# The seam between a selective scan's input stage and the scan: loads, a product buffer, waits and zeroing rearranged (one core)

## The chip, the cores and the metric

The kernel runs on one core of one Trainium2 chip. Its five engines are TensorE (PE), VectorE (DVE), ScalarE (ACT), GpSimd (POOL) and SyncE (SP, which here issues nearly all DMAs). Each engine runs its own list of instructions in order, and the lists meet only at semaphores and at barriers of all engines. The metric is the time of the whole kernel on the device in microseconds; the profile shows one execution, instruction by instruction.

## What is computed

The kernel is a stack of blocks on 8 sequences of 1024 tokens, 256 wide: a mixture of experts, causal attention, a second mixture, a channel mix, a Mamba block and a last channel mix. The change lies inside the Mamba block alone:

```python
xz = jnp.einsum('bld,ed->bel', h, in_proj_w)          # h: layer norm of x
u, z = jnp.split(xz, 2, axis=1)                       # 512 channels each
uc = _silu(causal_conv4(u) + conv_b)
dt, Bm, Cm = jnp.split(jnp.einsum('bdl,ed->ble', uc, x_proj_w), [64, 80], axis=-1)
delta = jax.nn.softplus(jnp.einsum('blr,dr->bdl', dt, dt_proj_w) + dt_proj_b)
# for every channel d and state n, along the 1024 steps:
state = exp(delta * A) * state + delta * uc * Bm
y[d] = sum over n of state * Cm                       # then y + uc * D, * silu(z), out_proj
```

## The kernel before

Three stages follow one another: `mamba_inputs` (L1810, names beginning `s1_`, printed as `s_`), `mamba_scan` (L2304, `s2_`) and `mamba_mix` (L2616). Tiles named `n_...` are allocated above the first two and live through both (`early`, L3048). At the end of each stage every engine reaches the end of its list, POOL clears the stage's semaphores, and a barrier of all engines follows (`Pool_.clear`, L72).

**The input stage** walks over 8 sequences b. For each, PE projects u and z, DVE makes the convolution, ACT the silu, PE x_dbl and the projection of dt for four groups j of 128 channels; ACT takes absolute value, exponential and logarithm, DVE the positive part, and the helper `deltas` (L1901) adds them to delta (`dl`, 128x1024) and multiplies with uc to the product delta*uc (`du`, three buffers). POOL does this for sequence b-1 while b is under way. For the last sequence, b = 7, DVE does all four (L2225). SP then stores dl to `dd` and du to `dud` in DRAM (its own `deltas`, L1922), each store 512 KB. With n = 4b + j, the product of row n stands in buffer n % 3, so the last one, n = 31, waits for the store of n = 28 (L1909).

**What the scan needs from the start** is fetched by the input stage in its last round: `dlt0`, the deltas of sequence 0, rows 0 to 127, in four loads of 512 KB (each to 32 partitions, L1970); `ct`, the weights C of sequence 0, in 16 loads of 128 KB (L1975), into the place where the deltas of the even sequences stood, so SP waits for the stores of those first (L1968); `duT0`, the turned products; and `diag`, matrices with the values of B on the diagonal, eleven groups of which are made ahead (`FIRST`, L1807) by DVE: five, then four, then the last two behind the last products (L2227). At the end SP waits until all stores have landed (L1984 to L1990); then comes the barrier.

**The scan** has 64 units for each sequence. In a unit ACT makes exp(delta*A) into one of four `hs`, PE makes the other factor in PSUM (`psB`, L2509, 32 matmuls), DVE scans along the tokens (L2585), POOL multiplies with ct into one of eight `hc` (L2611), and for every four units PE sums the hc into `psY` (`sums`, L2514). So that the first sums find numbers, DVE and POOL first fill all eight hc with zeros (L2571, L2595), and PE makes a zero psY from hc0 to hc3 (L2563). PE waits for all eight fills before that; ACT waits for a count that POOL gives after its five.

```python
L2559                pe.wait_ge(weighed, WEIGHED0)
L2560                pe.wait_ge(zeroed, 2 * NB - ZERO)
L2594                for k in range(ZERO):
L2595                    pool.memset(hc[k][:, :], 0.0).then_inc(weighed, 1)
L2597                pool.sem_inc(weighed, WEIGHED0 - ZERO)
```

The order on each engine is written by hand; nothing plans it.

## Time and profile before

| | us |
|---|---|
| median of 3 runs | 4509.47 (4507.01 to 4516.43) |
| the profiled execution | 4504.26 |
| its span in the profile | 4502.5 |
| first scan of the scan stage starts | 2896.0 |
| last scan starts | 4126.8 |

Over the whole span PE is busy 87%, DVE 67%, ACT 52%, POOL 52%; the engines stand out in different stages. Times below are microseconds from the start of the span. A row of the timeline gives start, duration, engine, source line, operation, output and inputs, how many, and in brackets how long the engine had been idle and what ended that. An engine's name with a q (SPq, PEq, POOLq) is its sequencer; a DMA row there is the issue of the transfer, not the transfer.

### The profile page before, as it was taken

The numbers are of one execution on the slowest core, as the hardware profiler recorded it, in microseconds if no ns is written. First come the engines' busy times: TensorE is split into PE (matmuls) and PEld (weight loads), VectorE is DVE, ScalarE is ACT, GpSimd is POOL, SyncE is SP. The second block draws the span as 40 slices with busy tenths as digits, with TensorE's granted clock in tenths as the row PEclk, the third lists the DMA queues.
The fourth block names the chain that finished last, engine by engine and source line by source line (L and its number), as shares of the span: only waits on it lengthen the run. The fifth ranks groups of instructions, "written<-read, shape, count | busy, mean of one in ns | idle before, by whom it ended". The sixth has DMA issues, their size and how long they took to land. (4 is left out here: it accounts for less than half of the span.)

```text
span 4502.5 us, 137363 instructions
## 1 busy us (share of the span) xinstructions
PE 3907.9 (87%) x58832; PEld 2625.7 (58%) x58832; DVE 3023.0 (67%) x5407; ACT 2321.2 (52%) x3853; POOL 2357.5 (52%) x1533
## 2 busy tenths in 40 slices
PE   4599788999999996379979799699999999997799
PEld 2366454344444444256657444488888788886577
DVE  6411255888888876631146576699899899997575
ACT  2121133676777772121235477667777777773233
POOL 1154434222222224034423255499999999998454
PEclk7799898999999998689989899899999999998899
DMA  7333367655666646333332376633333343343662
GB/s 222 109 55 50 86 221 220 91 96 94 98 98 98 98 83 228 95 92 50 51 87 66 140 283 247 195 96 94 103 102 92 98 104 97 98 106 106 238 227 75
DMA packets 339237, 550.36 MB, mean 122 GB/s; under 512 B 55440, under 2 KB 238768, under 8 KB 338608
## 3 DMA queue, kind: packets, MB, share of 16 engines
q1 hardware_dynamic: 285120, 467.27, 38.9%
q0 software_dynamic: 24576, 34.10, 4.7%
q10 hardware_dynamic: 28912, 40.02, 2.5%
q8 instruction: 468, 7.67, 0.8%
q14 instruction: 161, 1.32, 0.1%
HBM read 335.49 MB, written 212.32 MB: 122 GB/s over the span
## 5 line engine op out<-in xcount | busy, mean ns | idle before, releaser
L2611 POOL TENSOR_TENSOR s_hc<-s_hs,n_ct 128x1024 f32<-128x1024 f32 x512 | 1201.8, 2401 | 43.0 <-DVE s_hs L2585 42.6
L2585 DVE TENSOR_TENSOR_SCAN s_hs<-s_hs,s_psB 128x1024 f32<-128x1024 f32 x512 | 1132.3, 2269 | 107.9 <-PE s_psB L2509 88.9
L1380 DVE CUSTOM_DVE_ANT_0 a_masked<-a_psM,k_later 128x1024 f32<-128x1024 f32 (+7 forms) x1024 | 721.1, 750 | 129.2 <-PE a_psM L1439 113.9
L1362 ACT ACTIVATE a_wt<-a_psE 128x512 f32<-128x512 f32 (+1 forms) x1216 | 625.7, 578 | 253.8 <-PE a_psE L1470 249.0
L1341 POOL TENSOR_SCALAR_AFFINE_SELECT a_wt<-a_wt 128x512 f32<-128x512 f32 x256 | 163.2, 637 | 669.1 <-ACT a_wt L1362 669.1
L2509 PE MATMUL s_psB<-n_diag,n_duT 128*32 128x128 f32 x16384 | 488.3, 275 | 28.5 <-issue 20.7
L2509 PEld LDWEIGHTS s_psB<-n_diag,n_duT 128*32 128x32 f32 x16384 | 466.2, 111 | 71.7 <-issue 54.7
L2509 PEld LDWEIGHTS s_psB<-n_diag,s_duT 128*32 128x32 f32 x16384 | 457.6, 110 | 59.5 <-issue 51.7
L2509 PE MATMUL s_psB<-n_diag,s_duT 128*32 128x128 f32 x16384 | 473.7, 273 | 19.6 <-issue 19.4
L2461 ACT ACTIVATE s_hs<-s_dlt,n_aneg 128x1024 f32<-128x1024 f32 x256 | 293.8, 1148 | 170.0 <-POOL s_hc L2611 169.4
L2461 ACT ACTIVATE s_hs<-n_dlt,n_aneg 128x1024 f32<-128x1024 f32 x256 | 292.9, 1144 | 120.3 <-POOL s_hc L2611 97.9
L1439 PE MATMUL a_psM<-a_kst,a_qst 96*32 96x512 bf16 (+3 forms) x4608 | 323.7, 334 | 27.6 <-DVE a_mx L1380 22.1
L1470 PE MATMUL a_psE<-a_qst,a_kst 99*32 99x512 bf16 (+3 forms) x4608 | 323.3, 330 | 14.3 <-ACT a_wt L1362 8.5
L2524 PE MATMUL s_psY<-s_hc,n_gsum 128*32 128x512 f32 x2064 | 258.7, 596 | 8.4 <-POOL s_hc L2611 8.2
L1486 PE MATMUL a_psO<-a_wt,a_va 128*32 128x512 f32 (+3 forms) x2304 | 241.5, 491 | 2.5 <-issue 2.0
L2258 PE MATMUL s_ps<-n_diag,n_dlt 128*128 128x512 f32 x512 | 223.4, 597 | 1.3 <-ACT n_diag L2032 1.3
L1470 PEld LDWEIGHTS a_psE<-a_qst,a_kst 99*32 99x32 bf16 x4608 | 116.6, 96 | 176.0 <-ACT a_wt L1362 77.2
L1439 PEld LDWEIGHTS a_psM<-a_kst,a_qst 96*32 96x32 bf16 x4608 | 114.6, 97 | 166.3 <-DVE a_mx L1380 108.2
L726 POOL DMA_INDIRECT x<-m1f_y,m_slots x64 | 100.8, 1575 | 161.8 <-DVE m1f_y L784 150.1
L726 POOL DMA_INDIRECT x<-m2f_y,m_slots x64 | 100.9, 1577 | 161.1 <-DVE m2f_y L784 149.4
L2436 ACT ACTIVATE n_diag<-n_ident,s_bt 128x128 f32<-128x128 f32 x512 | 171.5, 389 | 12.8 <-ACT s_ys L2445 7.2
L748 ACT ACTIVATE m1f_mid<-m1f_psU,m_bu 128x512 f32<-128x512 f32 x80 | 55.0, 687 | 231.2 <-PE m1f_psU L816 231.1
(390 smaller groups left out, 6688.5 us busy)
## 6 DMA issues: line engine op xcount, KB each, us to landing
n_dlt<-dd SPq DMA_DIRECT2D x64, 512.0 KB, 7.9
s_dlt<-dd SPq DMA_DIRECT2D x64, 512.0 KB
a_qst<-qs SPq DMA_DIRECT2D x144, 128.0 KB, 6.1
a_kst<-ks SPq DMA_DIRECT2D x144, 128.0 KB, 6.6
yd<-s_ys ACTq DMA_DIRECT2D x33, 512.0 KB, 3.9
vs<-a_va ACTq DMA_DIRECT2D x32, 512.0 KB, 3.6
dud<-s_du SPq DMA_DIRECT2D x32, 512.0 KB, 4.6
n_ct<-bcd SPq DMA_DIRECT2D x128, 128.0 KB, 4.7
```

Source lines behind the costliest of these rows:

```text
L726: pool.indirect_dma_start(out=x_out, out_offset=bass.IndirectOffsetOnAxis(ap=slots[:, e, k:k + 1], axis=0), in_=y[u][:, j, :], in_offset=N ...
L1362: act.activation(wt[k % NW][:, x:x + c, 0:q1 - q0], psE[s % NE][:, 0:c * (q1 - q0)].rearrange("p (x q) -> p x q", x=c), ACT.Exp, scale=HD ...
L1380: dve.tensor_tensor_reduce(masked[u % 2][:, 0:w], psM[:, place[u]:place[u] + w], later[:, L - w:], 1.0, -3e38, ALU.add, ALU.max, mx[g % 2] ...
L1439: ins = pe.matmul(psM[m:m + QC, place[u] + c:place[u] + c + r], qst[g % HG][0:SK, x, j * P + m:j * P + m + QC], kst[g % HG][0:SK, x, c:c + ...
L1470: ins = pe.matmul(psE[s % NE][m:m + QC, x * (q1 - q0):(x + 1) * (q1 - q0)], kst[g % HG][0:SK + PARTS, x0 + x, kt * P + m:kt * P + m + QC], ...
L1486: ins = pe.matmul(psO[AUG * x:AUG * (x + 1), q0 % BANK:q0 % BANK + q1 - q0], va[g % HG][:, kt, x, :], wt[k % NW][:, x, 0:q1 - q0], start=( ...
L2258: ins = pe.matmul(dst[:, c:c + BANK], w_in[:, h, e * P:(e + 1) * P], hT[b % 2][:, h, c:c + BANK], start=(h == 0), stop=(h == DH - 1))
L2461: act.activation(hs[k % RING][:, :], dlt[j % 2][:, q % NB, :], ACT.Exp, scale=aneg[:, k:k + 1]).then_inc(dA_ready, 1)
L2509: ins = pe.matmul(psB[s][DG * m:DG * (m + 1), c * P:(c + 1) * P], duT[j % 2][:, c, DG * r:DG * (r + 1)], diag[:, place(NB * g + m, u), c, ...
L2524: ins = pe.matmul(psY[DG * r:DG * (r + 1), c:c + BANK], gsum[:, :], hc[NB * (g % 2) + r][:, c:c + BANK], start=(g == 0), stop=(g == NQ - 1))
L2585: dve.tensor_tensor_scan(hs[k % RING][:, :], hs[k % RING][:, :], psB[s][:, :], 0.0, ALU.mult, ALU.add).then_inc(scanned, 1)
L2611: pool.tensor_tensor(hc[NB * (g % 2) + r][:, :], hs[k % RING][:, :], ct[:, g, :], ALU.mult).then_inc(weighed, 1)
```

## The change

What it does, piece by piece:

- SP issues the four loads of `dlt0` ahead of the stores of row n = 27 (sequence 6, j = 3), and no longer after them and the stores of `bcd`. The 16 loads of `ct` stay where they were, behind the wait for the stores of the even sequences.
- Of the last sequence's rows, POOL makes j = 1 and DVE j = 0, 2, 3. The product n = 31 goes to a fourth place, `hc7` (which served for silu(z) of j = 3), and waits for the store of that, not for n = 28's.
- The last two groups of `diag` are made by ACT, 15 activations of 128x128, behind its copy to duT0.
- The semaphores of the stores of dl and du (`tail`) are allocated above both stages. The input stage no longer waits for those stores; in the scan SP waits for all of them before its first load, and POOL for the stores of n = 1, 4, ... 31 before it fills hc7. Above the stages this adds one clearing of semaphores and one barrier, behind the scan's own.
- dlt1, the three du and hc7 are shared by both stages. The scan fills hc4 to hc7 only, all on POOL. psY is made zero with a 128x128 tile of zeros, filled at the start of the input stage; PE does that before it waits for the four fills. ACT waits for no fill.

```diff
-        def summed(b):
-            return dl_ready if b < B - 1 else dl_last
...
+        LAST_BY_POOL = 1
+        BY_DVE_FIRST = FIRST[0:9]
...
+        def products(n):
+            return du[n % NDU] if n < IT_ * B - 1 else zs[3]
...
-            if n >= NDU:
+            if n == IT_ * B - 1:
+                eng.wait_ge(zs_stored[3], 16 * B)
+            elif n >= NDU:
                 eng.wait_ge(du_stored[n % NDU], 16 * (n // NDU))
...
+                    if b == B - 1:
+                        sp.wait_ge(z_ready, IT_ * B)
+                        for k in range(NB):
+                            sp.dma_start(dlt0[DG * k:DG * (k + 1), :, :],
+                                         dd[0][0:P, :].rearrange("(r d) t -> d r t", d=DG)).then_inc(dlt_loaded, 16)
                     if b:
                         deltas(b - 1, IT_ - 1)
...
-                    sp.wait_ge(dl_stored[u], 16 * IT_ * (B // 2))
-                for u in range(NDU):
-                    sp.wait_ge(du_stored[u], 16 * len(range(u, IT_ * B, NDU)))
...
+                deltas(pool, B - 1, LAST_BY_POOL)
...
+                for n, m in FIRST[len(BY_DVE_FIRST):]:
+                    for c in range(m):
+                        ins = act.activation(slot[:, n, c * P:(c + 1) * P], ident[:, :], ACT.Copy, scale=bt0[:, c, n:n + 1])
+                    ins.then_inc(late_made, 1)
...
-                for j in range(IT_):
+                for j in (0, 2, 3):
                     deltas(dve, B - 1, j)
-                diagonals(FIRST[9:])
...
+                dl_stored, du_stored = tail[0:2], tail[2:5]
+                for v in range(2):
+                    sp.wait_ge(dl_stored[v], 16 * IT_ * (B // 2))
+                for v in range(3):
+                    sp.wait_ge(du_stored[v], 16 * len(range(v, IT_ * B, 3)))
                 sequences(sp, step)
...
-                pe.wait_ge(weighed, WEIGHED0)
-                pe.wait_ge(zeroed, 2 * NB - ZERO)
                 for c in range(0, L, BANK):
-                    for r in range(NB):
-                        pe.matmul(psY[DG * r:DG * (r + 1), c:c + BANK], gsum[:, :], hc[r][:, c:c + BANK], start=True, stop=False)
+                    pe.matmul(psY[:, c:c + BANK], early["zero"][:, :], ct[:, 0, c:c + BANK], start=True, stop=False)
+                pe.wait_ge(zeroed, NB)
...
-                for k in range(ZERO, 2 * NB):
-                    dve.memset(hc[k][:, :], 0.0).then_inc(zeroed, 1)
...
-                for k in range(ZERO):
-                    pool.memset(hc[k][:, :], 0.0).then_inc(weighed, 1)
-                pool.wait_ge(weighed, ZERO)
-                pool.sem_inc(weighed, WEIGHED0 - ZERO)
-                pool.wait_ge(zeroed, 2 * NB - ZERO)
+                pool.sem_inc(weighed, WEIGHED0)
+                for k in range(NB, 2 * NB):
+                    if k == 2 * NB - 1:
+                        pool.wait_ge(tail[3], 16 * len(range(1, IT_ * B, 3)))
+                    pool.memset(hc[k][:, :], 0.0).then_inc(zeroed, 1)
+                pool.wait_ge(zeroed, NB)
...
+        tail = a.sems("dl_stored") + a.sems("du_stored", 3)
```

On SP, at the end of the input stage, before (`dd`, `dud`, `zsd`, `ucd`, `bcd` are in DRAM; the rows behind `n_ct<-bcd` are the stores of the last sequence):

```order
L1955 DMA zsd<-s_zs 128x1024
L1959 DMA ucd<-s_uc 128x4x1024
L1925 DMA dd<-n_ct 128x1024
L1926 DMA dud<-s_du 128x1024
L1964 DMA bcd<-s_xd 32x512 x2
L1970 DMA n_dlt<-dd 32x4x1024 x4
L1975 DMA n_ct<-bcd 32x1024 x16
L1925 DMA dd<-s_dl_0 128x1024
```

The same place in the changed kernel:

```order
L1966 DMA zsd<-n_hc 128x1024
L1970 DMA ucd<-s_uc 128x4x1024
L1974 DMA n_dlt<-dd 32x4x1024 x4
L1936 DMA dd<-n_ct 128x1024
L1937 DMA dud<-n_work 128x1024
L1980 DMA bcd<-s_xd 32x512 x2
L1986 DMA n_ct<-bcd 32x1024 x16
L1936 DMA dd<-n_dlt 128x1024
```

Only the four loads of dlt0 have moved, past the stores of row 27 and those of bcd.

On POOL, across the barrier between the stages, before:

```order
L1906 TENSOR_TENSOR n_ct<-s_pos,n_ct 128x1024
L1910 TENSOR_TENSOR s_du<-n_ct,n_diag 128x1024
L1912 UNCONDITIONAL_BRANCH
L75 ISA
L2592 UNCONDITIONAL_BRANCH
L2595 MEMSET s_hc 128x1024 x5
```

And in the changed kernel:

```order
L1915 TENSOR_TENSOR n_ct<-s_pos,n_ct 128x1024
L1921 TENSOR_TENSOR n_work<-n_ct,n_diag 128x1024
L1915 TENSOR_TENSOR n_dlt<-s_pos,n_dlt 128x1024
L1921 TENSOR_TENSOR n_work<-n_dlt,s_uc 128x1024
L1923 UNCONDITIONAL_BRANCH
L75 ISA
L2605 UNCONDITIONAL_BRANCH
L2611 MEMSET s_hc 128x1024 x3
L2611 MEMSET n_hc 128x1024
```

POOL has one more row of deltas ahead of the barrier and four fills behind it, the last of them (`n_hc` is hc7) behind a wait for stores.

## Rows read from the trace of the kernel before

**Rows 1.** The page's costliest groups: busy us, mean ns, idle us before and releaser.

```profile
L2611 POOL TENSOR_TENSOR s_hc<-s_hs,n_ct 128x1024 f32<-128x1024 f32 x512 | 1201.8, 2401 | 43.0 <-DVE s_hs L2585 42.6
L2585 DVE TENSOR_TENSOR_SCAN s_hs<-s_hs,s_psB 128x1024 f32<-128x1024 f32 x512 | 1132.3, 2269 | 107.9 <-PE s_psB L2509 88.9
```

**Rows 2.** Timeline of DVE, last row of the inputs and first scan.

```profile
2863.26 1.23 DVE L1906 TENSOR_TENSOR s_dl<-s_pos,s_dl 128x1024 f32<-128x1024 f32 x1 [1.20 <-ACT s_dl L2079]
...
2876.83 1.23 DVE L1910 TENSOR_TENSOR s_du<-s_dl,s_uc 128x1024 f32<-128x1024 f32 x1 [5.16 <-DMA dud<-s_du]
...
2895.98 2.29 DVE L2585 TENSOR_TENSOR_SCAN s_hs<-s_hs,s_psB 128x1024 f32<-128x1024 f32 x1 [7.11 <-ACT s_hs L2461]
```

**Rows 3.** Timeline of SP's queue: start and duration of issues.

```profile
2842.93 0.47 SPq L1959 DMA_DIRECT2D ucd<-s_uc  x1
2843.44 0.96 SPq L1925 DMA_DIRECT2D dd<-n_ct  x1
...
2853.47 1.91 SPq L1970 DMA_DIRECT2D n_dlt<-dd  x4
2855.41 7.58 SPq L1975 DMA_DIRECT2D n_ct<-bcd  x16
...
2866.18 0.43 SPq L1926 DMA_DIRECT2D dud<-s_du  x1
...
2878.46 0.43 SPq L1926 DMA_DIRECT2D dud<-s_du  x1
```

**Rows 4.** The tile s_du, 2860 to 2895: issue to landing of its stores.

```profile
DMA to landing us min/median/max: 5.7/10.6/10.7
```

**Rows 5.** SP's waits, 2700 to 2960: us in total, times, longest.

```profile
SPq L1968 <- DMA dd<-n_ct: 1.7, 1, 1.7
```

**Rows 6.** Stretches: length, then PE, PEld, DVE, ACT, POOL, PEclk, DMA share, GB/s.

```profile
2852.50:2854.50 2.00, 2.00 (x13) 0.94 (x9) 1.83 (x2) 2.00 (x3) 0.00 (x0) 1.00 0.28 95
2854.50:2873.00 18.50, 0.60 (x6) 0.36 (x4) 15.87 (x14) 14.21 (x16) 0.00 (x0) 0.65 1.02 225
2873.00:2883.50 10.50, 0.00 (x0) 0.00 (x0) 3.36 (x3) 0.00 (x0) 0.00 (x0) 0.50 1.00 400
```

**Rows 7.** Timeline of POOL at the end of its inputs and after the barrier.

```profile
2840.89 2.35 POOL L1910 TENSOR_TENSOR s_du<-n_ct,n_diag 128x1024 f32<-128x1024 f32 x1
2885.43 4.52 POOL L2595 MEMSET s_hc<- 128x1024 f32 x5 [42.20 <-POOLq L76]
```

**Rows 8.** Timeline of PE after the barrier.

```profile
2890.06 3.64 PE L2563 MATMUL s_psY<-s_hc,n_gsum 128*32 128x512 f32 x16 [34.96 <-POOLq L2597]
2893.47 7.60 PE L2509 MATMUL s_psB<-n_diag,n_duT 128*32 128x128 f32 x256
...
2902.61 7.16 PE L2509 MATMUL s_psB<-n_diag,n_duT 128*32 128x128 f32 x256
```

**Rows 9.** Stretches of PE alone: length, busy, PEclk, DMA share, GB/s.

```profile
2317.50:2320.50 3.00, 0.53 (x5) 1.00 1.09 349
...
2894.00:2894.50 0.50, 0.50 (x20) 0.65 0.00 0
...
4134.50:4138.50 4.00, 3.62 (x16) 0.50 0.00 0
4138.50:4143.00 4.50, 0.02 (x4) 0.50 0.28 117
```

**Rows 10.** Timeline of PE in the first channel mix.

```profile
2314.39 3.64 PE L1743 MATMUL c_ps<-c_ident,c_xn 128*128 128x128 f32 x16 [25.36 <-DVE c_xn L1689]
```

**Rows 11.** Timeline of ACT, end of its inputs and first diagonals of the scan.

```profile
2867.83 0.99 ACT L2125 COPY n_duT<-s_ps 128x1024 f32<-128x1024 f32 x1
...
2891.09 1.55 ACT L2436 ACTIVATE n_diag<-n_ident,n_bt 128x128 f32<-128x128 f32 x5
```

**Rows 12.** The line that ends the scan stage (L2381), on SP's queue.

```profile
L2381 SPq EVENT_SEMAPHORE  x1: 17/17/17, 4142.7 to 4142.7; - x1
```

**Rows 13.** Timeline of POOL, first instruction after the scan's barrier.

```profile
4143.28 0.10 POOL L2711 MEMSET s_neg_half<- 128x8 f32 x1 [8.45 <-POOLq L76]
```

**Rows 14.** Timeline of DVE inside the scan.

```profile
3210.41 2.29 DVE L2585 TENSOR_TENSOR_SCAN s_hs<-s_hs,s_psB 128x1024 f32<-128x1024 f32 x1 [5.79 <-PE s_psB L2509]
```

More of the change, by code:

```diff
@@ L1807, with mamba_inputs @@
 FIRST = [(n, sum(m == n for m, c in MADE_FIRST)) for n in range(NS) if (n, 0) in MADE_FIRST]
-def mamba_inputs(nc, tag, x_in, x_res, dd, dud, bcd, ucd, zsd, w, consts, early):
+def mamba_inputs(nc, tag, x_in, x_res, dd, dud, bcd, ucd, zsd, w, consts, early, tail):
     with ExitStack() as ctx:
@@ L1923, in deltas @@
                     n = IT_ * b + j
-                    sp.wait_ge(multiplied(b), made(b, j))
+                    sp.wait_ge(multiplied(b, j), made(b, j))
                     sp.dma_start(dd[b][j * P:(j + 1) * P, :], dl[b % 2][j][:, :]).then_inc(dl_stored[b % 2], 16)
-                    sp.dma_start(dud[b][j * P:(j + 1) * P, :], du[n % NDU][:, :]).then_inc(du_stored[n % NDU], 16)
+                    sp.dma_start(dud[b][j * P:(j + 1) * P, :], products(n)[:, :]).then_inc(du_stored[n % NDU], 16)
                 load(0)
@@ L1965, in _ @@
                     if b == B - 1:
-                        sp.wait_ge(z_ready, IT_ * B)
                         sp.wait_ge(dl_stored[0], 16 * IT_ * (B // 2))
-                        for k in range(NB):
-                            sp.dma_start(dlt0[DG * k:DG * (k + 1), :, :],
-                                         dd[0][0:P, :].rearrange("(r d) t -> d r t", d=DG)).then_inc(dlt_loaded, 16)
                         for g in range(NQ):
@@ L2301, in _, with mamba_scan @@
                         delta(dst, b, j)
-def mamba_scan(nc, tag, dd, dud, bcd, yd, early):
+def mamba_scan(nc, tag, dd, dud, bcd, yd, early, tail):
     NC = L // P
@@ L2318, in mamba_scan @@
     RING = 4
-    ZERO = 5
     BY_DVE = ()
@@ L2324, in mamba_scan @@
         bt = [early["bt0"], a.sb("bt1", [P, NC, NS])]
-        dlt = [early["dlt0"], a.sb("dlt1", [P, NB, L])]
-        duT = [early["duT0"], a.sb("duT1", [P, NC, P])]
-        du = a.sb("du", [P, L])
+        dlt = [early["dlt0"], early["dlt1"]]
+        duT = [early["duT0"][:, :, :], early["work0"][:, :].rearrange("p (c d) -> p c d", d=P)]
+        du, ys = early["work1"], early["work2"]
         hs = [a.sb(f"hs{k}", [P, L]) for k in range(RING)]
-        hc = [a.sb(f"hc{k}", [P, L]) for k in range(2 * NB)]
-        ys = a.sb("ys", [P, L])
+        hc = [a.sb(f"hc{k}", [P, L]) for k in range(2 * NB - 1)] + [early["hc7"]]
         psB = [a.ps(f"psB{k}", [P, L]) for k in range(3)]
```

42 lines of the change are left out of this document (25 added, 17 removed).

## The prediction, made before the changed kernel ran

> **What bounds the kernel now.** I began with the page's costliest groups: the scan stage, over a quarter of the kernel, runs at POOL's pace, 512 products of 2.40 us, beside 512 scans of 2.27 us on DVE [rows 1]. The change leaves that work alone. What it can move is the moment at which the stage's first scan starts, 2895.98 [rows 2], and the end of the stage, 4142.7 [rows 12]; everything behind follows with a barrier between, so a start that is x earlier ends the kernel x earlier.
>
> So I followed the first scan back. It waited for PE's first unit, begun at 2893.47 behind PE's zeroing of psY, 3.64 us from 2890.06 [rows 8]; that waited for POOL's five fills, 4.52 us from 2885.43 [rows 7]; these for the barrier; and the barrier for SP, which waits for the last store, issued at 2878.46 [rows 3] and landed 5.7 us later, at 2884.2 [rows 4]. That one was issued late because DVE's last product waited 5.16 us for a buffer [rows 2]: the store of n = 28, issued at 2866.18 [rows 3], took 10.7 us to land [rows 4].
>
> The stretches then say what lies under these waits. The DMA engines are busy without a pause from 2854.5 to 2883.5, first at 225 GB/s (the loads of dlt0 and ct, 4.2 MB), then at 400 GB/s (the eight stores of the last sequence, 4.2 MB) [rows 6]. Before that they pause: the share is 0.28 over 2 us [rows 6], since SP issued the loads at 2853.47 [rows 3], after a wait of 1.7 us for the store of row 27 [rows 5]. So the path up to 2884.2 is the DMA queue, and only the 11.8 us from there to the first scan are engines, barrier and fills.
>
> **Loads of dlt0 ahead (no gain by itself).** They now stand behind the ucd store of 2842.93 [rows 3]. 2.1 MB at 225 GB/s take 9.3 us of the engines [rows 6]. Row 27's dd store comes behind them, so it lands at 2853.45 + 9.3 = 2862.8, and ct may not be issued before. Its first bytes flow about 1.1 us after the issue, as those of dlt0 did (2853.47 to 2854.5), so from 2863.9; 9.3 us of ct end at 2873.2, where before it was 2873.0. The old pause is filled, and one as long opens ahead of ct. SP issues ct until 2862.8 + 7.6 = 2870.4 and the eight stores by 2874, before the queue runs dry. They take 10.5 us [rows 6] to 2883.7, and the last lands at about 2884.2, as now. Bounds: were the pause gone, 1.4 us earlier; if loads between stores cost the queue another such pause, 1.4 us later. I take no change.
>
> **Products and the fourth buffer.** Without the wait DVE's three rows take 2.4 us each, from 2863.26 to 2870.5; POOL's row takes 2 x 2.36 [rows 7] from about 2864.2. They are not seen side by side in this trace. If every one of these eight instructions excluded the others, the last product would be done at 2863.3 + 6 x 1.22 + 2 x 2.36 = 2875.3. The stores queued ahead of it keep the DMA engines busy until 2881 or so, so either way its store goes out behind them and lands at 2884.2. The cover is this queue; if it were shorter, the 4.8 us would count.
> For that pair the Trainium skill (SBUF — State Buffer, Who interferes with whom) has a rule against the change: a VectorE instruction with two SBUF inputs contends with a GpSimd instruction that reads SBUF. By it the last product comes at up to 2875.3, without it at 2870.5; no row here shows which.
>
> **Diagonals on ACT.** 15 activations at 1.55 / 5 = 0.31 us are 4.7 us behind the copy that ends at 2868.8 [rows 11]: 2873.5. The barrier needs ct's landing, about 2874, too. With the 1.2 us from 2884.2 to 2885.43 for both barriers and the clearing it opens at about 2875.5, or 2877.5 if the products exclude each other. That is 8 to 10 us earlier than now, and all of it is slack, for the reason that follows.
>
> **The store's wait moves to POOL.** POOL fills hc4 to hc6 in 2.7 us, then waits for the store of n = 31, which is the last in the queue. It lands at 2884.2; one fill of 0.90 us (4.52 / 5) [rows 7]; PE, which waits for four fills, starts its first unit at 2885.1. PE's zeroing lies ahead of that wait and is hidden. ACT has its first factors ready long before. SP's loads for the scan, behind the same stores, start at 2884.3 instead of 2886.3, 5 us ahead of the first scan where they were 10; they feed turns and units 18 us further on, so I cost that at nothing.
>
> **The first unit.** Four units take 7.16 us at the full clock [rows 8], 1.79 each, and twice that, 3.58, at 1.2 GHz. Before, PE had worked since 2890.06 when the clock rose near 2894.35 [rows 9], so its first unit was mostly at 2.4 GHz. Now PE makes its zeroing at about 2876 (for two wide matmuls in place of eight narrow ones I take the old 3.6 us; nine would be hidden too), then rests for over 5 us. I take the low clock: 2885.1 + 3.58 + 0.3 (the hand-over to DVE that the old rows leave) = 2889.0. The second unit needs at most 2.3 us more, as long as one scan, so nothing is lost there. Gain at the first scan: 2895.98 - 2889.0 = 7.0.
>
> **The added barrier.** From 4142.7, where the scan's list ends [rows 12], to POOL's next instruction at 4143.28 [rows 13], one clearing and one barrier take 0.6 us. A second pair follows it, with nothing beside it: +0.6.
>
> **Sum.** -7.0 + 0.6 = -6.4 us. Against the profiled execution, 4504.3, that is 4497.9, with a span of 4496.1; this execution lies 5.2 us below the median of the runs, and against the median it is 4509.5 - 6.4 = 4503.1.
>
> **Rivals.**
>
> *The clock is up (-8.2, 4501.3).* In the channel mix a burst of 3.64 us begun at 2314.39 [rows 10] was followed by 3 us at the full clock, most of them idle [rows 9]; in the scan's last sums a burst as long was followed by 4.5 us at the low one [rows 9]. If PE's zeroing acts as the first did and the clock holds to 2885, the unit takes 1.79: first scan at 2887.2, 8.8 earlier, less 0.6. Against it: the rest now lasts longer than those 3 us.
>
> *The last store is early (-13.8, 4495.7).* If loads and stores overlapped on the engines and the queue were empty by 2871, the store would land 5.7 us after its issue, at 2877. Then the barrier rules: open 2875.5, four fills to 2879.1, PE already working, first unit about 2.1 + 0.3: scan at 2881.6, 14.4 earlier, less 0.6. With products that exclude each other the store lands at 2881.8 and -8.8 is left, 4500.7. For it: products and issues are indeed 7 us earlier. Against it: a share of 1.0 over 29 us, and 10.7 us for a store behind others [rows 4, 6].
> The Trainium skill (DMA: Bandwidth & Descriptors, Queues, rings and completion order) speaks against it as well: descriptors of one queue are consumed in ring order on each engine, and the semaphore's increment lands only behind that engine's earlier writes. By that rule it is 4503.1 and not 4495.7; the 10.7 us agree.
>
> *Stalls in the scan (slower, 4514.7).* At 3210.41 a scan waited 5.79 us for PE [rows 14]. The change shifts the code and the phase of the stage. One more such stall leaves -0.6; from the second on it is slower, by 2 x 5.8 - 6.4 = 5.2, and three make it more than 0.2%. For it: DVE waits 88.9 us for PE in all [rows 1]. Against it: no wait or buffer inside the scan is changed.
>
> *The wait is not removed at all.* That is my forecast in part: it only changes its owner, from SP ahead of the barrier to POOL behind it.
>
> **How the numbers follow.** Forecast 0.66, clock up 0.12, store early 0.14, stalls 0.05, something unseen 0.03. The unknown pause gives the forecast its own range, 4501.7 to 4504.5; runs of this kernel scatter by several us around it. The first two cases hold 0.78; to reach 0.8 the range takes in the shorter form of the early store and goes toward the full one: 4497 to 4508. A measurement of this kernel tells about 0.2%, 9.0 us, from no change. The forecast lies within; so does half of the clock's case; the early store is faster in most of its forms. Faster 0.24, within 0.72, slower 0.04.
>
> **What would show it.** In the changed kernel: dlt0 issued near 2843.5 and the DMA engines busy until then with no pause before 2862; ct issued from 2862.8 +-1.5; DVE's products without a gap, 1.22 us each beside POOL or longer; the barrier open before 2878; POOL idle before its fourth fill, released by a store of dud at 2884 +-1.4; the first scan at 2889; PEclk 0.5 during PE's first unit. I am wrong if POOL's fourth fill follows the third without a wait, if the fill comes after 2887, or if the scan stage, first scan to last, is not 1231 us long to within 3.

## The result and the profile after

The changed kernel took 4499.53 us (median of 14 runs, 4484.62 to 4506.55) beside 4510.09 for the kernel before on the same chip (14 runs). The ratio is 0.9962, with a 95% interval of 0.9949 to 0.9974. Its profiled execution took 4501.33 us, with a span of 4499.6. The ratio stands for 17 us; the medians differ by 10.6, and the kernel before scatters over 22 us in its runs. Two further comparisons of the same two kernels gave 0.9959 (0.9938 to 0.9980) and 0.9958 (0.9942 to 0.9974). The time lies in the predicted range, but the kernel is clearly faster, where "within 0.2%" was forecast.

The page's costliest groups of the changed kernel, to hold against [rows 1]:

```profile
L2598 DVE TENSOR_TENSOR_SCAN s_hs<-s_hs,s_psB 128x1024 f32<-128x1024 f32 x512 | 1132.0, 2269 | 122.5 <-PE s_psB L2527 112.4
L2625 POOL TENSOR_TENSOR s_hc<-s_hs,n_ct 128x1024 f32<-128x1024 f32 x448 | 1055.4, 2397 | 44.1 <-DVE s_hs L2598 42.7
```

Duration and number of the scans are as before; the idle time of DVE before them (122.5 us, 107.9 before) is what differs from one execution to the next. The seam itself, in the timeline of SP's queue (all units as in the first part):

```profile
2840.05 0.47 SPq L1970 DMA_DIRECT2D ucd<-s_uc  x1
2840.56 4.85 SPq L1974 DMA_DIRECT2D n_dlt<-dd  x4
...
2859.87 7.28 SPq L1986 DMA_DIRECT2D n_ct<-bcd  x16
...
2872.67 0.80 SPq L1937 DMA_DIRECT2D dud<-n_hc  x1
```

The whole seam lies 2.88 us earlier than in the profile before, because of stages ahead of it that the change doesn't touch; so I measure from the issue of the ucd store, 2840.05 here and 2842.93 before [rows 3]. The loads of dlt0 follow it at once, ct is issued 19.8 us behind it, and the last store 32.6 us behind it, where it was 35.5. DVE, then POOL, then PE in the timeline of the same execution:

```profile
2860.37 1.23 DVE L1915 TENSOR_TENSOR n_dlt<-s_pos,n_dlt 128x1024 f32<-128x1024 f32 x1 [1.20 <-ACT n_dlt L2090]
2861.64 3.25 DVE L1921 TENSOR_TENSOR n_work<-n_dlt,s_uc 128x1024 f32<-128x1024 f32 x1
2864.81 3.36 DVE L1915 TENSOR_TENSOR n_dlt<-s_pos,n_dlt 128x1024 f32<-128x1024 f32 x1
...
2870.60 1.22 DVE L1921 TENSOR_TENSOR n_hc<-n_dlt,s_uc 128x1024 f32<-128x1024 f32 x1
```

```profile
2863.88 3.21 POOL L1921 TENSOR_TENSOR n_work<-n_dlt,s_uc 128x1024 f32<-128x1024 f32 x1
2875.07 2.73 POOL L2611 MEMSET s_hc<- 128x1024 f32 x3 [7.98 <-POOLq L76]
2880.76 0.95 POOL L2611 MEMSET n_hc<- 128x1024 f32 x1 [2.96 <-DMA dud<-n_hc]
```

```profile
2875.33 3.75 PE L2578 MATMUL s_psY<-n_ct,n_zero 128*128 128x512 f32 x4 [23.11 <-PEq L76]
2882.15 6.28 PE L2527 MATMUL s_psB<-n_diag,n_duT 128*32 128x128 f32 x177 [3.07 <-POOL n_hc L2611]
2885.43 6.64 DVE L2598 TENSOR_TENSOR_SCAN s_hs<-s_hs,s_psB 128x1024 f32<-128x1024 f32 x3 [13.61 <-PE s_psB L2527]
```

POOL's fourth fill sits 2.96 us idle until the store of dud from `hc7` has landed, and PE's first unit waits for that fill. From the ucd store to the first scan it is now 45.38 us, before 53.05 [rows 2, 3]: the seam gave 7.7. Stretches of PE alone (length, busy, PEclk, DMA share, GB/s) show the clock under the first unit:

```profile
2879.00:2882.00 3.00, 0.09 (x1) 0.50 0.34 139
2882.00:2883.50 1.50, 1.35 (x28) 0.50 0.77 98
2883.50:2885.50 2.00, 2.00 (x60) 0.72 0.80 211
```

At the end of the scan, POOL's first instruction behind both barriers:

```profile
4140.26 0.10 POOL L2725 MEMSET s_neg_half<- 128x8 f32 x1 [8.88 <-POOLq L76]
```

POOL was idle 8.88 us there, and 8.45 before [rows 13]: the second clearing and barrier cost 0.43 us. From the issue of the last yd store to this MEMSET the two traces show the same difference, 4.01 us against 3.58. So the seam and its barrier together explain 7.2 us of the 17 that the ratio stands for. The rest is not in the seam.

### The profile page after: what moved, and what is told of

Same layout as the page of the kernel before. It is cut to its first block and busy times, and to the rows that moved or that the text cites. A ratio compares the mean times of both kernels' runs of the same rounds, so it can differ in the third digit from the quotient of the medians.

```text
span 4499.6 us, 137359 instructions
## 1 busy us (share of the span) xinstructions
PE 3903.9 (87%) x58820; PEld 2618.8 (58%) x58820; DVE 3019.8 (67%) x5400; ACT 2326.0 (52%) x3868; POOL 2363.1 (53%) x1535
## 5 line engine op out<-in xcount | busy, mean ns | idle before, releaser
L2598 DVE TENSOR_TENSOR_SCAN s_hs<-s_hs,s_psB 128x1024 f32<-128x1024 f32 x512 | 1132.0, 2269 | 122.5 <-PE s_psB L2527 112.4
L2625 POOL TENSOR_TENSOR s_hc<-s_hs,n_ct 128x1024 f32<-128x1024 f32 x448 | 1055.4, 2397 | 44.1 <-DVE s_hs L2598 42.7
L2479 ACT ACTIVATE s_hs<-n_dlt,n_aneg 128x1024 f32<-128x1024 f32 x512 | 586.6, 1146 | 275.7 <-POOL s_hc L2625 221.1
L2527 PEld LDWEIGHTS s_psB<-n_diag,n_work 128*32 128x32 f32 x16384 | 456.6, 110 | 60.9 <-issue 53.1
L2527 PE MATMUL s_psB<-n_diag,n_work 128*32 128x128 f32 x16384 | 474.4, 273 | 18.1 <-issue 17.5
L748 ACT ACTIVATE m2f_mid<-m2f_psU,m_bu 128x512 f32<-128x512 f32 x80 | 54.9, 687 | 231.1 <-PE m2f_psU L816 231.0
```

The source lines that it names most:

```text
L2479: act.activation(hs[k % RING][:, :], dlt[j % 2][:, q % NB, :], ACT.Exp, scale=aneg[:, k:k + 1]).then_inc(dA_ready, 1)
L2527: ins = pe.matmul(psB[s][DG * m:DG * (m + 1), c * P:(c + 1) * P], duT[j % 2][:, c, DG * r:DG * (r + 1)], diag[:, place(NB * g + m, u), c, ...
L2598: dve.tensor_tensor_scan(hs[k % RING][:, :], hs[k % RING][:, :], psB[s][:, :], 0.0, ALU.mult, ALU.add).then_inc(scanned, 1)
L2625: pool.tensor_tensor(hc[NB * (g % 2) + r][:, :], hs[k % RING][:, :], ct[:, g, :], ALU.mult).then_inc(weighed, 1)
```

## The experiments

Two accounts of the rest were on the table. **S**: the seam is the whole gain, and what lies beyond it is chance. **P**: the scan stage itself became shorter. Of the change, only one piece reaches all of that stage: psY is made zero by two matmuls of 128 columns where it was eight of 32, so the code of PE behind it, the scan's loop with it, stands earlier. By how much, the trace tells: it has each of these calls as two matmuls with a weight load each (16 matmul rows before [rows 8], 4 in the change), so six calls fewer are 12 matmuls, or 24 instructions. "Place" below counts PE's instructions (matmuls and weight loads in the trace) against the kernel before; the expectations, written beforehand, count calls. All ratios are to the kernel before on the same chip, with 95% intervals.

### Repeats, and the change taken apart (four kernels on one chip)

a_before is the kernel before once more, a_after the changed one. b_layout has the change's allocation of tiles and nothing else:

```diff
-        zs = [slot[:, 20 + j, :] for j in range(3)] + [a.sb("zs3", [P, L])]
+        zs = [slot[:, 20 + j, :] for j in range(3)] + [early["hc7"][:, :]]
...
-        du = [a.sb(f"du{u}", [P, L]) for u in range(NDU)]
+        du = [early[f"work{u}"][:, :] for u in range(NDU)]
...
-        dlt = [early["dlt0"], a.sb("dlt1", [P, NB, L])]
+        dlt = [early["dlt0"], early["dlt1"]]
```

> The kernel before, unchanged, timed against itself, as a measure of scatter and as a second trace of it. The seam theory (the change gains about 7.7 us between the inputs' last rows and the first scan, and the rest of the measured 10 to 17 us is scatter of the other stages): ratio 1.000, interval at least 0.001 wide each way; in the trace 53.0 us from the issue of the last ucd store to the first scan, as in the first trace, and a scan stage (first scan to last) that differs from 1230.8 us by up to 8. The rival that something else in the change also speeds the scan stage: here too 1.000, but the scan stage stays within 2 us of 1230.8.

> The changed kernel again, for a second ratio and a second trace. Seam theory: ratio about 0.9983 (-7.3 us), 45.4 us from the issue of the ucd store to the first scan to within 0.5, and the scan stage anywhere between 1225 and 1242 us. Rival (scan stage made faster): ratio 0.996 to 0.997 again, and a scan stage below 1230.

> The kernel before with nothing but the change's allocation: dlt1, the three product buffers, ys, hc7 and a tile of zeros that nobody uses are allocated above both stages; order, waits and fills are those of before. Seam theory: ratio 1.000 within its interval, 53.0 us from the ucd store to the first scan. Rival (the places of the tiles in memory speed the scan): ratio 0.9975 to 0.999, with a shorter scan stage.

Measured: a_before 1.0005 (0.9991 to 1.0019), a_after 0.9959 (0.9938 to 0.9980), b_layout 0.9998 (0.9984 to 1.0013). A comparison of this kernel with itself is good to 0.15%, the gain repeats, and where the tiles lie has no effect that this comparison can tell.

c_nofill7 is the changed kernel without the fill of hc7. Its first sums then read what the last product left in hc7, into a psY whose result is not used. PE waits for three fills, POOL for the last store only behind them:

```diff
-                pe.wait_ge(zeroed, NB)
+                pe.wait_ge(zeroed, NB - 1)
...
-                for k in range(NB, 2 * NB):
-                    if k == 2 * NB - 1:
-                        pool.wait_ge(tail[3], 16 * len(range(1, IT_ * B, 3)))
+                for k in range(NB, 2 * NB - 1):
                     pool.memset(hc[k][:, :], 0.0).then_inc(zeroed, 1)
-                pool.wait_ge(zeroed, NB)
+                pool.wait_ge(zeroed, NB - 1)
+                pool.wait_ge(tail[3], 16 * len(range(1, IT_ * B, 3)))
```

> The changed kernel, but hc7 is not filled with zeros: the sums of the first four tiles read the product that stands in it, and their result goes to the unused part of yd. POOL waits for the last store after its three fills, and PE waits for three fills only. If the last store's landing is what PE's first unit waited for (seam theory), PE goes from its zeroing straight into the first unit at 3.8 us after the barrier opens, 3 us earlier, and the clock is up sooner: the first scan 3.5 to 4.5 us earlier than in the changed kernel, 41 us after the ucd store; ratio about 0.9975 against before. If the store was not what held it, nothing moves.

Measured: 0.9945 (0.9924 to 0.9965), in the median 1.8 us below a_after. Its timeline:

```profile
2852.49 0.46 SPq L1970 DMA_DIRECT2D ucd<-s_uc  x1
...
2889.39 3.75 PE L2578 MATMUL s_psY<-n_ct,n_zero 128*128 128x512 f32 x4 [24.73 <-PEq L76]
...
2893.07 7.14 PE L2527 MATMUL s_psB<-n_diag,n_duT 128*32 128x128 f32 x241
...
2895.46 6.65 DVE L2598 TENSOR_TENSOR_SCAN s_hs<-s_hs,s_psB 128x1024 f32<-128x1024 f32 x3 [11.19 <-ACT s_hs L2479]
```

The first unit follows the zeroing without a gap and has reached DVE 2.39 us later, and the first scan comes 42.97 us behind the ucd store (45.38 in the change, 44.03 in a_after). The wait for the last store is gone from the path, and the barrier and PE's zeroing rule, near to what the prediction's second rival has; it is worth 1 to 2.5 us, not the 3.5 to 4.5 expected, and the ratio lies far below the 0.9975 that the seam theory gave.

### The other pieces (four kernels on one chip)

d_fills is the kernel before with the zeroing part alone: four fills on POOL, PE's two matmuls from the tile of zeros ahead of its wait. f_dve4 is the change with all four last products on DVE. g_oldload is the change with the loads of dlt0 back behind the stores of bcd. Their core:

```diff
# d_fills, on the kernel before
-                pe.wait_ge(weighed, WEIGHED0)
-                pe.wait_ge(zeroed, 2 * NB - ZERO)
...
-                    for r in range(NB):
-                        pe.matmul(psY[DG * r:DG * (r + 1), c:c + BANK], gsum[:, :], hc[r][:, c:c + BANK], start=True, stop=False)
+                    pe.matmul(psY[:, c:c + BANK], early["zero"][:, :], ct[:, 0, c:c + BANK], start=True, stop=False)
+                pe.wait_ge(zeroed, NB)
# f_dve4, on the changed kernel
-                deltas(pool, B - 1, LAST_BY_POOL)
...
-                for j in (0, 2, 3):
+                for j in range(IT_):
```

> The kernel before with the zeroing part of the change alone: POOL fills hc4 to hc7, PE makes psY zero from a tile of zeros as soon as the barrier opens, ACT waits for no fill; own buffers, old waits, old loads. Seam theory: PE's first unit starts 3.8 us after the barrier instead of 8.0, the first scan about 4 us earlier, ratio 0.9991. Rival P (PE's code in front of the scan is six matmuls shorter, so the scan's code lies elsewhere and is fetched with fewer stalls, worth some 8 us in the stage): ratio 0.997 to 0.9975, and a scan stage of about 1232 us instead of about 1240.

> The changed kernel with all four of the last products on DVE. In the changed kernel's trace DVE's product took 3.25 us and the next sum 3.36 us while POOL worked on its row, against 1.23 alone. Contention theory: all eight DVE instructions take 1.22 to 1.25 us again, the last product ends at the same time within 0.5 us, and the time is that of the changed kernel, since the queue of stores covers it: ratio 0.996. If POOL's share were what makes the change fast, it would be 0.997 or more.

> The changed kernel with the loads of dlt0 in their old place, behind the stores of row 27 and of bcd. Seam theory (the pause of the DMA queue is only moved): first scan 45.4 +-0.7 us after the ucd store, ratio as the changed kernel's, 0.996. If loading ahead saves the pause: first scan 1.5 us later here. A rise of the ratio by 0.001 or more would say that the loads' place is worth more than the seam shows.

Measured: d_fills 0.9973 (0.9957 to 0.9989), f_dve4 0.9957 (0.9941 to 0.9973), g_oldload 0.9959 (0.9945 to 0.9974). In d_fills the first scan is 50.08 us behind the ucd store, 3.2 earlier than in before and a_before (53.05 and 53.55), which is 0.07% of the time; the ratio says 0.27%. That was the first sign of P.

Timeline of DVE in f_dve4, where POOL is idle meanwhile:

```profile
2883.69 1.22 DVE L1915 TENSOR_TENSOR n_dlt<-s_pos,n_dlt 128x1024 f32<-128x1024 f32 x1
2884.94 1.23 DVE L1921 TENSOR_TENSOR n_work<-n_dlt,s_uc 128x1024 f32<-128x1024 f32 x1
```

All eight instructions of DVE take 1.22 or 1.23 us there. So the 3.25 and 3.36 us of DVE, and the 3.21 of POOL where it took 2.35 [rows 7], came of the two engines working side by side. And it costs nothing: f_dve4 is no faster than the change. In g_oldload POOL's fourth fill, which starts when the last store has landed, and SP's ucd store stand like this:

```profile
2843.44 0.46 SPq L1970 DMA_DIRECT2D ucd<-s_uc  x1
...
2854.03 2.31 SPq L1980 DMA_DIRECT2D n_dlt<-dd  x4
...
2884.68 0.95 POOL L2610 MEMSET n_hc<- 128x1024 f32 x1 [4.26 <-DMA dud<-n_hc]
```

That is 41.24 us behind the ucd store. With the loads ahead it is 40.71 in the change, and 40.3 to 41.1 over all eight such traces: the loads' move is worth half a microsecond against the change's own trace, and between 0.2 and 1.0 us over all.

### The place of PE's code

e_pad is the change with eight matmuls of 32 columns in its zeroing; k_turns6 has the change's two, and six transposes more at the end of PE's list in the input stage. Both were meant to put the scan's code back where it was, the one at the scan's start, the other ahead of the barrier, where PE has nothing to do. Only e_pad does: a transpose is one matmul in the trace where a call of the zeroing is two, so k_turns6 goes half the way back, to where l_minus3 (below) stands too. The first lines of the pages of e_pad, k_turns6 and h_place (the kernel before has x58832):

```profile
PE 3910.7 (87%) x58832; PEld 2634.2 (58%) x58832; DVE 3021.4 (67%) x5400; ACT 2325.2 (52%) x3868; POOL 2360.4 (52%) x1535
PE 3913.2 (87%) x58826; PEld 2624.5 (58%) x58826; DVE 3021.1 (67%) x5400; ACT 2326.0 (52%) x3868; POOL 2362.7 (52%) x1535
PE 3902.4 (87%) x58820; PEld 2611.2 (58%) x58820; DVE 3022.5 (67%) x5407; ACT 2321.2 (51%) x3853; POOL 2357.1 (52%) x1533
```

o_turns6_2 is k_turns6 again, beside n_after2, the changed kernel again, on one chip. j_nofill7_pad is c_nofill7 with e_pad's zeroing. h_place is the kernel before with one edit, i_more with the opposite one:

```diff
# e_pad, on the changed kernel
-                    pe.matmul(psY[:, c:c + BANK], early["zero"][:, :], ct[:, 0, c:c + BANK], start=True, stop=False)
+                    for r in range(NB):
+                        pe.matmul(psY[DG * r:DG * (r + 1), c:c + BANK], early["zero"][:, 0:DG], ct[:, 0, c:c + BANK], start=True, stop=False)
# k_turns6, on the changed kernel
-                        for c in range(LT):
+                        for c in (0, 0, 0, 0, 0, 0, *range(LT)):
                             ins = pe.transpose(dst[:, c * P:(c + 1) * P], du_rows[:, c * P:(c + 1) * P], ident[:, :])
# h_place, on the kernel before
-                    for r in range(NB):
-                        pe.matmul(psY[DG * r:DG * (r + 1), c:c + BANK], gsum[:, :], hc[r][:, c:c + BANK], start=True, stop=False)
+                    pe.matmul(psY[:, c:c + BANK], hc[0][:, 0:P], hc[0][:, c:c + BANK], start=True, stop=False)
# i_more, on the kernel before
-                    for r in range(NB):
+                    for r in (0, 1, 2, 3, 4, 4, 4):
```

> The changed kernel, but psY is made zero by eight matmuls of 32 columns of weights, as many instructions as before the change, instead of two; all else is the change's. Same time for PE in front of its wait, so the seam is as in the changed kernel (first scan 45.4 us after the ucd store). Rival P: the gain falls to that of the seam, ratio 0.998, scan stage about 1240 us. If the place of PE's code is not it: ratio 0.996 as the changed kernel, scan stage about 1232.

> The kernel before, with one edit: PE makes the zero psY by two matmuls of all 128 columns, with the zero tile hc0 as weights, in place of eight of 32 columns. Waits, fills, loads, products and buffers stay those of before; the code of PE from the scan on stands six matmuls earlier, as it does in the change. Theory P (the place of PE's code in memory sets how long the scan stage lasts): first scan 385 us behind the input stage's barrier as before, the scan stage from first to last scan about 1231 us where kernels with the old place had 1240, the sum of DVE's gaps near 71 us where they had 80, ratio 0.998 (0.9965 to 0.9990). Theory S (the gain is the seam alone, the rest chance): ratio 1.000, scan stage 1240.

> The kernel before, with six more matmuls of 32 columns (from the zero tile hc4) in PE's zeroing of psY: the same edit in the other direction, code of PE from the scan on six matmuls later. Cost at the first scan: about 2.5 us more of PE's zeroing on the path (six at 3.64 us for eight), 388 us behind the input stage's barrier. Theory P: a third place, so the scan stage may take any length from 1231 to 1245 us; ratio 0.998 to 1.002, less 0.0006 for the zeroing; it tells whether earlier is better, or only that place. Theory S: ratio 1.0006, scan stage 1240.

> c_nofill7 with eight matmuls in PE's zeroing of psY instead of two (weights 32 columns wide, cut from the tile of zeros), so that PE's code stands where it stood before, as in e_pad. Theory P: what e_pad lost against the change is lost here too, 0.0031 of the time: ratio 0.9976 where c_nofill7 had 0.9945 to 0.996; scan stage near 1240 us, first scan 375 us behind the input stage's barrier. Theory S: ratio as c_nofill7, 0.9945 to 0.996, scan stage near 1231.

> The changed kernel with six more transposes of 128x128 at the end of PE's list in the input stage (chunk 0 of the turned products, repeated), in place of e_pad's six more matmuls at the scan's start. PE's code of the scan stands where e_pad had it, and nothing is added at the scan's start; duT0 is about 1 us later, which the stores hide. Theory P: ratio 0.999 as e_pad, scan stage 1240 us. Rival Z (it was the narrow zeroing itself, its clock or its timing, that cost e_pad its gain): ratio 0.996, scan stage 1231 us.

> The changed kernel once more, as the measure for the next run on the same chip. Theories P and S alike: ratio 0.996, scan stage near 1231 us.

> k_turns6 once more, beside the changed kernel on the same chip: six transposes more at the end of PE's list in the input stage, nothing else. Theory P: slower than n_after2 by about 0.0025 of the time, ratio 0.9985, scan stage 1240 us or more. Rival Z: ratio as n_after2, within 0.0007.

l_minus3 (on the kernel before: one wide matmul for the first bank, four narrow ones for the second), m_turns26 (the kernel before with 26 transposes more), p_turns32 (the change with 32 more) and q_nofill7_turns16 (c_nofill7 with 16 more) try other places:

> The kernel before, with half of h_place's edit: the first bank of psY is made zero by one matmul of 128 columns, the second by four of 32 as before, so PE's code of the scan stands three matmuls earlier, where h_place had six. Theory P, graded (each matmul by which the code is earlier gives its share): ratio 0.998. Theory P, threshold (some place between is crossed): 0.996 or 1.000, nothing between. Theory S (h_place was chance): 1.000.

> The kernel before, with 26 more transposes of 128x128 at the end of PE's list in the input stage (chunk 0 of the turned products, repeated; 3.5 us of PE there, ahead of the barrier and hidden by the stores). PE's code of the scan stands 26 matmuls later. Theory P with a period of 32 matmuls (six earlier is the same place as 26 later): ratio 0.996 to 0.998, scan stage near 1231 us. Theory P without such a period (earlier is better, later no worse or worse): 1.000 or above, scan stage 1240 us or more. Theory S: 1.000.

> The changed kernel with 32 more transposes of 128x128 at the end of PE's list in the input stage, in place of k_turns6's six. They take 32 x 0.136 = 4.4 us of PE and delay the copy to duT0 and ACT's diagonals behind it by up to as much, to about 2878, which may open the barrier up to 3 us later but leaves the last store and so the first scan where they are within 1 us. Theory P with a period of 32 matmuls: ratio as the changed kernel's, 0.996, where six more gave 0.9987 and 0.997. Theory P without that period: 0.998 or above. Theory S: 0.996.

> c_nofill7 with 16 more transposes of 128x128 at the end of PE's list in the input stage (2.2 us of PE): half the supposed period. Is there a better place than the change's? Theory P: any ratio from 0.994 (as good a place as the change's, less c_nofill7's 1 to 2 us) to 0.999; above 0.9965 it is a worse place. Theory S: 0.9945 to 0.996 as c_nofill7.

What all runs gave. "Seam" is from the issue of the ucd store to the first scan, "stage" from the first scan to the end of the last one, both in the one profiled execution. "Rest" is what neither explains: 4520 us x (ratio - 1), plus the seam's gain (53.3 less its length), less 0.4 us where there is a second barrier. For the change that is -17.2 + 7.9 - 0.4 = -9.7.

| kernel | place | ratio (95%) | seam us | stage us | rest us |
|---|---|---|---|---|---|
| a_before | 0 | 1.0005 (0.9991 to 1.0019) | 53.55 | 1243.0 | +2.0 |
| b_layout | 0 | 0.9998 (0.9984 to 1.0013) | 53.20 | 1250.8 | -0.8 |
| e_pad | 0 | 0.9990 (0.9975 to 1.0004) | 45.61 | 1244.0 | +2.8 |
| j_nofill7_pad | 0 | 0.9981 (0.9962 to 1.0000) | 43.28 | 1243.7 | +1.0 |
| k_turns6 | -12 | 0.9970 (0.9955 to 0.9985) | 45.87 | 1248.4 | -6.5 |
| o_turns6_2 | -12 | 0.9987 (0.9969 to 1.0006) | 45.88 | 1251.4 | +1.1 |
| l_minus3 | -12 | 0.9994 (0.9972 to 1.0015) | 53.74 | 1240.2 | -3.2 |
| the change | -24 | 0.9962 (0.9949 to 0.9974) | 45.38 | 1240.9 | -9.7 |
| a_after | -24 | 0.9959 (0.9938 to 0.9980) | 44.03 | 1227.5 | -9.7 |
| n_after2 | -24 | 0.9958 (0.9942 to 0.9974) | 45.44 | 1241.4 | -11.5 |
| c_nofill7 | -24 | 0.9945 (0.9924 to 0.9965) | 42.97 | 1236.8 | -14.9 |
| d_fills | -24 | 0.9973 (0.9957 to 0.9989) | 50.08 | 1235.0 | -9.0 |
| f_dve4 | -24 | 0.9957 (0.9941 to 0.9973) | 44.28 | 1229.4 | -10.8 |
| g_oldload | -24 | 0.9959 (0.9945 to 0.9974) | 46.41 | 1230.5 | -12.0 |
| h_place | -24 | 0.9956 (0.9939 to 0.9974) | 53.37 | 1239.1 | -20.0 |
| q_nofill7_turns16 | +8 | 0.9985 (0.9970 to 1.0001) | 43.37 | 1260.3 | +2.8 |
| i_more | +24 | 1.0000 (0.9982 to 1.0019) | 58.27 | 1243.0 | -5.0 |
| p_turns32 | +40 | 0.9969 (0.9948 to 0.9989) | 44.54 | 1235.5 | -5.7 |
| m_turns26 | +52 | 0.9967 (0.9947 to 0.9986) | 53.09 | 1245.1 | -14.7 |

The rest is -12.2 us in the mean of the eight kernels at place -24 (standard error 1.3), +1.3 in the four at place 0 (0.8), and -2.9 in the three at -12 (2.2). Runs on one chip share their runs of the kernel before; within each of the three comparisons that hold both places, -24 lies 13, 13 and 21 us below 0. h_place settles that the gain outside the seam comes of this edit: with the seam untouched, six calls fewer on PE ahead of the loop made the kernel 0.44% faster (by more than the 0.1 to 0.35% expected). It could still have been the narrow zeroing itself. Against that stand k_turns6 and o_turns6_2, which have the change's wide zeroing and lose the gain wholly or in part by transposes ahead of the barrier: 0.9970, and 0.9987 beside n_after2's 0.9958 on the same chip. The intervals of that pair still touch; the counts below show the cause more firmly.

In the profiles the stage shows the same thing. It is 1242.9 us in the mean of the five executions at place 0 (standard error 2.8; the kernel before among them, with 1233.1) and 1235.1 in that of the eight at place -24 (1.9). POOL, whose pace bounds the stage, stands idle between its products for 44.7 us in the mean at place 0 and 36.1 at -24, about the same difference. Single executions at one place scatter by 14 to 18 us, which is why one profile of each told so little. On one chip, n_after2 first, then o_turns6_2, in the page's groups and those of PE:

```profile
L2598 DVE TENSOR_TENSOR_SCAN s_hs<-s_hs,s_psB 128x1024 f32<-128x1024 f32 x512 | 1131.4, 2268 | 123.7 <-PE s_psB L2527 109.6
L2527 PE MATMUL s_psB<-n_diag,n_duT 128*32 128x128 f32 x16384 | 486.3, 277 | 28.7 <-issue 19.0 <-ACT n_diag L2454 4.6 <-DVE s_hs L2598 3.7
```

```profile
L2598 DVE TENSOR_TENSOR_SCAN s_hs<-s_hs,s_psB 128x1024 f32<-128x1024 f32 x512 | 1132.8, 2269 | 132.7 <-PE s_psB L2527 123.8
L2527 PE MATMUL s_psB<-n_diag,n_duT 128*32 128x128 f32 x16384 | 492.0, 277 | 45.7 <-issue 41.7 <-POOL n_hc L2611 2.0 <-DVE s_hs L2598 1.4
```

DVE waits 14 us longer for PE in o_turns6_2, and PE has in this group, half of its units, 23 us more of idle time (in the other half 2 us less) that the profile calls "issue": it waited for nothing that the profile shows. Where these pauses fall depends on the place. Timeline of PE and DVE around the 23rd scan of the stage, in a_before (place 0):

```profile
2952.47 5.19 PE L2509 MATMUL s_psB<-n_diag,s_duT 128*32 128x128 f32 x180
2959.20 2.27 PE L2509 MATMUL s_psB<-n_diag,s_duT 128*32 128x128 f32 x74 [1.54 <-issue]
2959.94 4.46 DVE L2585 TENSOR_TENSOR_SCAN s_hs<-s_hs,s_psB 128x1024 f32<-128x1024 f32 x2 [0.93 <-PE s_psB L2509]
```

and in h_place (place -24):

```profile
2939.69 15.35 DVE L2584 TENSOR_TENSOR_SCAN s_hs<-s_hs,s_psB 128x1024 f32<-128x1024 f32 x7
...
2944.13 5.42 PE L2509 MATMUL s_psB<-n_diag,s_duT 128*32 128x128 f32 x192
2950.66 1.96 PE L2509 MATMUL s_psB<-n_diag,s_duT 128*32 128x128 f32 x64 [1.11 <-DVE s_hs L2584]
```

In a_before PE's pause makes DVE wait 0.93 us; in h_place PE pauses 12 matmuls further on (192 behind the sums, not 180), between two units, and DVE has seven scans without a gap. I worked out the gap ahead of each of the 512 scans from their starts. Ahead of the 23rd all five executions at place 0 have one, of 0.4 to 0.9 us, and none of the eight at place -24; ahead of the 137th it is the other way round (0.4 to 1.2 us in all eight at -24). The three at -12 have the first, and two of them the second. The sum over the stage is 7.5 us less at place -24 than at 0. Of that, 2.5 are in two places, the turns of the loop, scans 129 and 257, where all executions stall: 5.9 us each in the mean at place 0, 4.6 at -24. In a_before:

```profile
3218.77 8.88 PE L2509 MATMUL s_psB<-n_diag,n_duT 128*32 128x128 f32 x217 [1.98 <-issue]
...
3220.79 2.29 DVE L2585 TENSOR_TENSOR_SCAN s_hs<-s_hs,s_psB 128x1024 f32<-128x1024 f32 x1 [5.65 <-PE s_psB L2509]
```

The carrier is PE's own code. The page of the changed kernel lists it among the DMA queues (packets, MB, share):

```profile
q8 instruction: 468, 7.67, 0.8%
```

468 packets of 16 KB; over PE's 117,640 matmuls and weight loads that is 65 bytes each, so I take this queue for PE's instructions coming in. In the scan stage 279 or 280 of these packets come, mostly 3.4 to 6.3 us apart.

The traces bear that out. I counted PE's instructions in order through the scan stage, and took every pause of over 0.5 us from one weight load to the next with no other instruction between. In the 20 executions there are 1106, and 967 of them (87%) stand at one position in 256 instructions, to within one: at 195 in the first turn of the loop, 33 in the second, 127 in the third and in the straight code behind it. That is the same in all 20, whatever the place; it moves by 94 where the loop jumps back, as a loop of 17,758 instructions must make it, and not where it runs on. A pause that belongs to a step of the program does shift with the place: one is at 5 or 6 at place 0, at 249 or 250 at -12, at 237 or 238 at -24. And 98% of these pauses end 2.2 to 3.2 us after the start of a packet of q8: the pause of a_before above ends 2.86 us behind one, and so does that of h_place, which the profile had put down to DVE. So PE stands still at the edge of a block until the block has come. It does so 48 times in an execution, at about one edge in six, for 1.3 us in the mean. These pauses sum to 66 us at place 0 (five executions) and 56 at -24 (eight): the size of the gain. A shift of the code by 24 instructions moves the edges against the units, and so changes at which of them PE is late and whether DVE and POOL feel it.

The Trainium skill (Runtime: NRT & Kernel Launch, Instruction fetch mechanics) says the same of the blocks, 16 KiB or 256 instructions each, calls the crossing of a boundary "mostly hidden", and says that a taken branch out of the window has to wait for its block. The size agrees with the packets and with the 256 of the count, the branch with the 5 to 6 us at the loop's turns. "Mostly hidden" is true of the number, five edges in six here, but at the others PE stands still for 56 to 66 us in this stage.

What stays open is the rule by which a place is good. Place -12, half the way, has no gain that can be told (-2.9 us in the mean of three, standard error 2.2), though half of the gain is not excluded. Places +8 and +24 are not clearly better than 0 (i_more's longer zeroing cost its seam 5.0 us where 2.5 was expected). m_turns26 (-14.7) and p_turns32 (-5.7) were meant as one place, with a period of 32 calls in mind; counted in the trace they stand 12 instructions apart, at +52 and +40, and the stage of m_turns26 is not short, 1245.1 us. So they are no test of a period, and it is not shown. The period to expect from the blocks is 256 instructions, and no run shifts the code by that.

None of these beat c_nofill7, which at 0.9945 is the fastest of all; its interval overlaps that of the change.

## Why the prediction was right, and where it was wrong

**Loads of dlt0 ahead: right.** ct was issued 19.8 us behind the ucd store, forecast 19.9 (2862.8). g_oldload puts the gain of the move at 0.2 to 1.0 us, inside the bounds of -1.4 to +1.4.

**Products and the fourth buffer: right, and the dear form came about.** The last product ends 31.8 us behind the ucd store, at 2874.7 on the scale of before, close to the 2875.3 of full exclusion. f_dve4 showed both halves of the step: without POOL beside it DVE takes 1.22 each, and it is worth nothing, since the queue covers it. The Trainium skill's rule (SBUF — State Buffer, Who interferes with whom) held: 3.25 us beside POOL's reads, 1.22 without.

**Diagonals on ACT, and the barrier: right.** The barrier opened 35.0 us behind the ucd store, 2877.9 on the scale of before, where 2875.5 or 2877.5 stood, and the delay was slack.

**The store's wait moves to POOL: right.** It landed 0.6 us earlier than forecast (40.7 behind the ucd store against 41.3), and POOL's fourth fill waited for it. What it won there the fill and its hand-over to PE lost, 1.39 us where 0.90 stood, so PE's first unit began at 42.1, forecast 42.2.

**The first unit: mis-sized by 0.6 us.** It took 3.28 us to the first scan with its hand-over, not 3.88, since the clock rose before it ended (0.72 in the mean of 2883.5 to 2885.5). The truth lay between the forecast and the first rival. The seam gave 7.7 us where 7.0 stood.

**The added barrier: mis-sized.** 0.43 us, not 0.6.

So the sum of -6.4 was -7.2 in the trace, and by that sum alone the answer "within 0.2%" would have been right: the two kernels that have the seam and the old place of the code, e_pad and j_nofill7_pad, gave 0.9990 and 0.9981. That 4499.5 still lies in the range of 4497 to 4508 is luck: the range was widened for the early store, which did not come, and the sum has no term for the scan.

**The step that failed stands in the first paragraph**: "The change leaves that work alone", and with it the condition at the end that the scan stage stays 1231 us. The sum put the scan stage at no change, and the runs show it, beyond the seam, 12 to 13 us shorter (rest -12.2 against +1.3). I had taken 1231 from a single execution that was the shortest of the five at its place (their mean is 10 us longer), and I read the zeroing of psY only for its time on the path, 3.6 us either way, not for the 24 instructions that it takes out of PE's list ahead of a loop of over 1200 us. The rival "stalls in the scan" did name the cause, that the change shifts the code, and priced a stall at 5.8 us from a row that is the loop's turn. But it let the shift go one way only, slower, with a chance of 0.05. The 88.9 us that DVE waits for PE and the 43.0 that POOL waits for DVE [rows 1] were the rows that should have opened it to both sides: a stage whose bound engine is idle for 43 us can give as well as take. The measured 12 us are as much as two such stalls, with the other sign, but are not two: of the 7.5 us by which the gaps ahead of the scans differ, 2.5 lie at the loop's turns, and the rest is spread over many gaps.

**The early store** did not come about in the change, and the case behind its price, the barrier ruling, was seen in c_nofill7: 42.97 us to the first scan where the rival had 38.7 (2881.6), since the barrier opened 36.6 us behind the ucd store, not 32.6, and PE's zeroing stood in the path.

## What to carry to other kernels

When a change adds or removes instructions on an engine ahead of a long unrolled loop, the loop's own time may move though nothing in it changed, here by 0.3% of the kernel. So test a gain of that size against a control that keeps the number of instructions, or against the count alone (here one line made 0.44%), before it is put down to what the edit was for. Count them in the trace, not in the source: six calls were 24 instructions here in one line and 12 in another, and a control meant as exact stood only half-way. Pauses that stand every time at the same position in 256 instructions, and not at the same step of the program, tell such stalls from waits. And a wait at a seam is worth what comes next behind it: here 12 us of engines, barrier and fills gave way to the last store, and under 8 were won.

## What the hardware showed that I had not expected

- Twenty-four instructions of PE fewer ahead of the scan made the kernel 12 to 13 us shorter beyond the seam (8 kernels against 4; 8 us in the profiled stages).
- PE stands still for 1.3 us in the mean at about one in six of the edges between 16 KB blocks of its code, 48 times in this stage, and goes on 2.2 to 3.2 us after a block's packet begins. The edges stand still while the code ahead moves the units over them.
- Each of the two jumps back of the loop costs DVE 3.4 to 7.8 us of waiting for PE.
- A VectorE product of 1.23 us took 3.25 and 3.36 us beside POOL's, and POOL's 3.21 instead of 2.35; in the same overlap POOL's first instruction took 2.44.
- PE's clock stood at 0.50 through 3.75 us of matmuls and 3 us of rest, and rose only some 2.5 us into the next work, the first unit, by the mean of 0.72 over 2883.5 to 2885.5.
